# A two-layer transformer kernel: the order of work between attention stretches set per engine by a list scheduler

## The diff under test

Each item of a dense stretch now carries the name of one engine, and each engine goes through a list of its own (`Plan.of`). The lists come from `Weave`: every item's part on every engine is an operation with a duration, the operations it waits for, and, for transfers, a time to landing; the list scheduler takes at each step, of the operations that could start first on any engine, the one with the longest chain behind it. `mixture`, `tiles`, `closing` and `opening` state these operations; the fixed places are gone. The windows keep their order. The instructions of the items stay the same but for three things: the first item `up` of a mixture on PE now also does `routes_in` (the transposes of the route), which stood in `spread`; the wait for the copied route stays in `spread`; and DVE's `up` has one more wait (`hid_ready`).

```diff
@@ -123,14 +123,23 @@
 
     def add(self, *item):
         self.items.append(item)
+        self.only.append(None)
+
+    def of(self, engine):
+
+        return [item for item, who in zip(self.items, self.only) if who in (None, engine)]
 
     def in_ring(self, what, *how):
         self.ring.append(PAIRS[len(self.ring) % 2])
+        if what == "piece":
+            self.last_piece[how[0]] = len(self.ring)
         self.add(what, len(self.ring) - 1, *how)
 
     def put(self, *item):
         if item[0] in ("piece", "turn_max", "outputs", "front_turn", "front_logits"):
             self.in_ring(*item)
+        elif item[0] == "gate":
+            self.gate(*item[1:])
...
-    def mixture(self, b, which, beside=()):
-
-        todo = [[] for _ in range(4 * 2 * CHUNKS[which])]
-        for at, item in beside:
-            todo[min(int(at), len(todo) - 1)].append(item)
-        for n in range(2 * CHUNKS[which]):
-            for part, what in enumerate(("gate", "up", "spread", "down")):
-                if what == "gate":
-                    self.gate(b, which, n)
-                elif what != "down":
-                    self.add(what, b, which, n)
-                elif n:
-                    self.add("down", b, which, n - 1)
-                    if n - 1 == CHUNKS[which] - 1:
-                        self.add("mixed", b, which, 0)
-                for item in todo[4 * n + part]:
-                    self.put(*item)
-        self.add("down", b, which, 2 * CHUNKS[which] - 1)
-        self.add("mixed", b, which, 1)
...
+class Weave:
+
+
+    def __init__(self):
+        self.ops, self.end, self.free, self.placed = [], {}, {}, {}
+        self.todo = {engine: [] for engine in ("PE", "ACT", "DVE", "POOL", "SP")}
+
+    def op(self, engine, item, took, *after, lands=0.0):
+
+        self.ops.append((engine, item, took, [k for k in after if k is not None], lands))
+        self.todo[engine].append(len(self.ops) - 1)
+        return len(self.ops) - 1
+
+    def heads(self):
+
+        for k in [k for todo in self.todo.values() for k in todo]:
+            engine, item, took, after, lands = self.ops[k]
+            if all(d in self.end for d in after):
+                yield max([0.0] + [self.end[d] + self.ops[d][4] + (LAT if self.ops[d][0] != engine else 0.06) for d in after]), k
+
+    def place(self, plan, k, at):
+        engine, item, took, after, lands = self.ops[k]
+        self.end[k] = at + took
+        self.todo[engine].remove(k)
+        if item not in self.placed:
+            plan.put(*item)
+            self.placed[item] = plan.items.pop()
+            plan.only.pop()
+        plan.items.append(self.placed[item])
+        plan.only.append(engine)
+        return self.end[k]
+
+    def run(self, plan):
+
+        ops, tail = self.ops, [0.0] * len(self.ops)
+        for k in reversed(range(len(ops))):
+            tail[k] += ops[k][2] + ops[k][4]
+            for d in ops[k][3]:
+                tail[d] = max(tail[d], tail[k] + LAT)
+        while len(self.end) < len(ops):
+            heads = [(max(at, self.free.get(ops[k][0], 0.0)), k) for at, k in self.heads()]
+            first = min(heads)[0]
+            _, k = max((tail[k], -k) for at, k in heads if at <= first + 0.1)
+            start = next(at for at, n in heads if n == -k)
+            self.free[ops[-k][0]] = self.place(plan, -k, start)
+
+
-FRONT_TILES = ["encode"] + [f"{what}{t}" for t in range(T) for what in ("scores", "turn_p", "values")]
-BEFORE = ["moments", "normal0", "normal1", "var_c", "turn", "q", "k", "first_parts", "c", "v", "second_parts", "third_parts",
-          "v_c", "qk_c", "rotate0", "rotate1", "rotate2", "turn_c", "parts_c0", "parts_c1", "parts_c2"]
-AFTER = ["turn_c", "up", "res0", "res1", "moments", "normal0", "normal1", "turn_t", "logits", "shift", "weights",
-         "top0", "top1", "top2", "top3", "top4", "turn_h", "project", "bias", "join"]
...
+    def tiles(w, b):
+
+        def do(engine, stage, took, *after):
+            return w.op(engine, ("front", b, stage), took, *after)
+        used = do("ACT", "encode", 1.1, do("PE", "encode", 2.0))
         out = []
-        for stage, place in zip(BEFORE, BEFORE_AT):
-            out.append((place, ("before", b, stage)))
-            if stage == "third_parts":
-                out += [(place, ("parts_out", b, 0)), (place, ("stack_in", PER * b)), (place, ("stack_in", PER * b + 1)), (place, ("stage_v", PER * b))]
-        out += [(BEFORE_AT[-1] + 1, ("parts_out", b, 1)), (BEFORE_AT[-1] + 1, ("stack_in", PER * b + 2))]
-        pieces = PIECES[0]
-        lo, hi = 53, 117
-        out += [(lo + i * (hi - lo) / len(pieces), ("piece", PER * b, i)) for i in range(len(pieces))]
-        out += [(hi, ("maxima", PER * b)), (hi + 1, ("turn_max", PER * b)), (hi + 1, ("max_rows", PER * b))]
-        return sorted(out, key=lambda pair: pair[0])
+        for t in range(T):
+            top = do("DVE", f"scores{t}", 0.15 + 0.13 * (t + 1), do("PE", f"scores{t}", 0.1 + 0.24 * (t + 1), used))
+            p = do("ACT", f"scores{t}", 0.45 + 0.115 * (t + 1), top)
+            turned = do("ACT", f"turn_p{t}", 0.18 + 0.115 * (t + 1), do("PE", f"turn_p{t}", 0.12 * (t + 1), p))
+            used = do("DVE", f"values{t}", 0.65, do("PE", f"values{t}", 0.25 * (t + 1), turned))
+            out.append(used)
+        return out
+
+    def mixture(w, b, which, xT, routed, halves, freed=(), mixed=None):
+
+        gates, ups, taken, scaled, hids, downs = [], [], [], [], [], []
+        steps, out = 2 * CHUNKS[which], []
+        for n in range(steps + 1):
+            if n < steps:
+                def do(engine, what, took, *after):
+                    return w.op(engine, (what, b, which, n), took, *after)
+                at = do("PE", "gate", 0.88, last(taken), last(ups), xT if n == 0 else None, *(freed if n == 0 else ()))
+                gates.append(do("ACT", "gate", 0.6, at, last(scaled, 2), last(gates)))
+                ups.append(do("PE", "up", 1.9 if n == 0 else 0.88, at, last(scaled), routed if n == 0 else None, mixed if n == 0 else None))
+                scaled.append(do("DVE", "up", 0.7 if which else 1.4, gates[-1], ups[-1], last(scaled), last(hids, 2)))
+                taken.append(gates[-1] if which else scaled[-1])
+                at = ups[-1]
+                if n == 0:
+                    at = do("ACT", "up", 1.1, ups[-1])
+                if which == 0 or n % 2 == 0:
+                    at = do("PE", "spread", 0.3, at, last(hids))
+                elif n % 2:
+                    at = do("PE", "spread", 0.0, at)
+                hids.append(do("DVE", "spread", 0.7, scaled[-1], at, last(downs), last(hids)))
+            if n:
+                downs.append(w.op("PE", ("down", b, which, n - 1), 1.05, hids[n - 1], last(out), last(downs)))
+                if n in (CHUNKS[which], steps):
+                    half = n // CHUNKS[which] - 1
+                    out.append(w.op("DVE", ("mixed", b, which, half), 0.7 if which else 1.5, downs[-1], halves[half]))
+                    if which:
+                        w.op("SP", ("mixed", b, 1, half), 0.45, out[-1])
+        return out, (taken[-1], scaled[-1], hids[-1], out[-1])
+
+    def closing(w, b):
+
+        def do(engine, stage, took, *after):
+            return w.op(engine, ("after", b, stage), took, *after)
+        c = do("ACT", "turn_c", 1.3, do("PE", "turn_c", 0.9))
+        up = do("PE", "up", 1.3, c)
+        res = chain(w, "after", b, "DVE", (("res0", 1.6), ("res1", 1.6)), up)
+        var = do("ACT", "moments", 2.9, do("DVE", "moments", 1.3, res))
+        norm = chain(w, "after", b, "DVE", (("normal0", 1.3), ("normal1", 1.1)), var)
+        xT = do("ACT", "turn_t", 1.3, do("PE", "turn_t", 1.0, norm, res))
+        shift = do("DVE", "shift", 0.6, do("PE", "logits", 2.0, xT))
+        e = do("ACT", "shift", 0.3, shift)
+        turned = do("ACT", "turn_h", 1.1, do("PE", "turn_h", 1.0, shift))
+        routed = chain(w, "after", b, "DVE", (("weights", 0.8), ("top0", 0.9), ("top1", 1.0), ("top2", 0.9), ("top3", 1.2), ("top4", 1.6)), e)
+        project = do("DVE", "project", 1.3, do("PE", "project", 2.0, turned))
+        joined = chain(w, "after", b, "DVE", (("bias", 1.2), ("join", 1.2)), project)
+        return xT, routed, project, joined
+
+    def opening(w, b, mixed, project, tiled):
+
+        def do(engine, stage, took, *after):
+            return w.op(engine, ("before", b, stage), took, *after)
+        root = do("ACT", "moments", 2.3, do("DVE", "moments", 1.5, mixed))
+        n0 = do("DVE", "normal0", 2.0, root)
+        n1 = do("DVE", "normal1", 1.1, n0)
+        var = do("ACT", "var_c", 0.3, n0)
+        xT = do("ACT", "turn", 1.3, do("PE", "turn", 1.0, n1, project))
+        q = do("DVE", "q", 1.3, do("PE", "q", 2.0, xT, tiled))
+        k = do("ACT", "k", 1.3, do("PE", "k", 2.0, xT))
+        one = do("ACT", "first_parts", 2.0, q, k)
+        c = do("ACT", "c", 1.1, do("PE", "c", 2.0, k))
```

(118 more changed lines are left out.)

## The computation

```
x  = L0_attn_encoding                      # (4, 1024, 128), float32
xn = layernorm(x)
x  = x + attn0(xn, R) + moe0(xn)           # one causal head: softmax(xn R xn^T) xn
                                           # 16 experts of 64, top 2 (sigmoid), and a shared one
xn = layernorm(x)
x  = x + attn1(xn) + ffn1(xn)
# attn1: 16 heads of 8, full softmax over 1024 keys, output projection
# ffn1:  h = rmsnorm(xn); c = h @ w_down (128 -> 64); 16 heads of 4 with rotary, causal;
#        r = xn + heads @ w_up; 8 experts of 256, top 2 (softmax), on rmsnorm(r); r + sum
```

## Where the time went without the edit

| | |
|---|---|
| Time, median of 3 runs | 2246.97 us (2246.34 to 2249.02) |
| The profiled execution: its own time | 2252.58 us |
| Its span | 2250.8 us |
| Mean granted TensorE clock | 0.968 |
| PE (matmul) busy | 2073.5 us (92%) |
| DVE busy | 1566.1 us (70%) |
| ACT busy | 1218.3 us (54%) |
| Chain that ended last | PE 82%, DVE 10%, ACT 4%, issue 3% |

### Profiler output for the unedited kernel

The page is one execution under the profiler, slowest core; times in us unless marked ns, Lnnn a source line. Parts: engine busy times, 40 slices in busy tenths (PEclk is TensorE's granted clock), DMA queues, the critical chain, the costliest instruction groups (busy, mean ns, idle before and its releaser), DMA issues.

```text
span 2250.8 us, 33625 instructions
## 1 busy us (share of the span) xinstructions
PE 2073.5 (92%) x12004; PEld 958.7 (43%) x12088; DVE 1566.1 (70%) x2854; ACT 1218.3 (54%) x2329; POOL 127.6 (6%) x251
## 2 busy tenths in 40 slices
PE   5957999998999999998999999999899999999889
PEld 3621233435655323343656523333465632334355
DVE  5567887745679688673758888775566978877254
ACT  1232677774351667777343367777524256777722
POOL 2000001100000001100000000110000000110000
PEclk9966999999999999999999999999999999999989
DMA  4051100100042010100006010010003301010000
GB/s 152 1 146 23 29 15 25 30 2 1 1 130 44 6 29 17 38 16 2 1 18 156 6 29 15 25 30 2 1 1 102 72 6 29 16 29 17 1 1 10
DMA packets 46983, 71.75 MB, mean 32 GB/s; under 512 B 7968, under 2 KB 17120, under 8 KB 46432
## 3 DMA queue, kind: packets, MB, share of 16 engines
q1 hardware_dynamic: 46816, 69.61, 11.8%
HBM read 46.25 MB, written 22.54 MB: 31 GB/s over the span
## 4 chain that ended last, share of the span: by engine, by line
PE 82%; DVE 10%; ACT 4%; issue 3%; DMA 1%; POOL 1%; SPq 0%; DVEq 0%; ACTq 0%; POOLq 0%
PE ps L1407 18%; PE ps L1382 16%; PE ps L1351 15%; PE ps L1277 7%; PE ps L1285 7%; PE ps L1257 7%; DVE row_max L908 4%; PE ps L1417 2%; PE ps L1208 1%; ACT prob L1102 1%; PE ps L1196 1%; PE ps L1384 1%; PE ps L1177 1%; PE ps L1202 1%; DVE prob L813 1%
## 5 line engine op out<-in xcount | busy, mean ns | idle before, releaser
L1102 ACT ACTIVATE prob<-ps 128x512 f32<-128x512 f32 (+3 forms) x1792 | 864.9, 555 | 346.9 <-PE ps L1382 258.4
L908 DVE TENSOR_REDUCE row_max<-ps 128x1 f32<-128x1024 f32 x512 | 606.6, 1219 | 102.7 <-PE ps L1351 102.1
L1382 PE MATMUL ps<-q_stack,k_stack 96*128 96x512 bf16 (+4 forms) x1760 | 544.4, 363 | 33.3 <-ACT prob L1102 18.5
L1351 PE MATMUL ps<-k_stack,q_stack 96*128 96x512 bf16 (+4 forms) x1740 | 521.8, 371 | 26.1 <-DVE row_max L908 12.7
L905 DVE CUSTOM_DVE_ANT_0 tmp<-ps,const_b 128x128 f32<-128x128 f32 (+7 forms) x512 | 371.7, 756 | 131.4 <-PE ps L1351 118.1
L1407 PE MATMUL ps<-prob,v_ones 128*32 128x512 f32 (+3 forms) x3584 | 437.2, 560 | 2.8 <-ACT prob L1102 2.2
L1382 PEld LDWEIGHTS ps<-q_stack,k_stack 96*128 96x128 bf16 (+1 forms) x1792 | 172.8, 98 | 354.6 <-ACT prob L1102 223.4
L1351 PEld LDWEIGHTS ps<-k_stack,q_stack 96*128 96x128 bf16 (+1 forms) x1792 | 151.1, 99 | 380.0 <-issue 100.5
L1045 ACT ACTIVATE prob<-ps 128x512 f32<-128x512 f32 x128 | 76.4, 597 | 295.8 <-PE ps L1277 295.7
L1257 PEld LDWEIGHTS ps<-wd,prob 128*128 128x128 f32 (+1 forms) x1600 | 207.1, 192 | 56.7 <-issue 37.1
L1257 PE MATMUL ps<-wd,prob 128*128 128x128 f32 (+1 forms) x1600 | 214.7, 277 | 5.3 <-DVE prob L813 5.3
(11 more groups left out here) (178 smaller groups left out, 1526.8 us busy)
## 6 DMA issues: line engine op xcount, KB each, us to landing
k_stack<-scratch_k SPq DMA_DIRECT2D x48, 256.0 KB, 6.5
q_stack<-scratch_q SPq DMA_DIRECT2D x48, 256.0 KB, 7.0
scratch_k<-tmp SPq DMA_DIRECT2D x36, 256.0 KB, 2.6
k_stack<-scratch_k SPq DMA_DIRECT2D x96, 64.0 KB, 2.2
q_stack<-scratch_q SPq DMA_DIRECT2D x96, 64.0 KB, 2.2
scratch_k<-tmp SPq DMA_DIRECT2D x36, 128.0 KB, 3.9
scratch_q<-tmp SPq DMA_DIRECT2D x12, 256.0 KB, 2.4
xx<-in_x SPq DMA_DIRECT2D x4, 512.0 KB, 4.1
```

The lines of the kernel that those rows point to most:

```text
L908: dve.tensor_reduce(nm[G % 2][:, t, j:j + 1], ring_pair(r)[:], AX_X, ALU.max).then_inc(s["ring_used"], 1)
L1102: act.activation(p_slot(v, j)[:, lo - at:hi - at], bank(UNIT_BANKS[u % 3])[:, 0:hi - lo], ACT.Exp, scale=SCALES[kind_of(G)]).then_inc(s["p ...
L1351: ins = pe.matmul(ring_pair(r)[:, lo:hi], queries(G, j)[:, t * P:(t + 1) * P], keys(G, j)[:, lo:hi], start=True, stop=True)
L1382: ins = pe.matmul(dst[:, 0:hi - lo], keys(G, j)[:, kc * P:(kc + 1) * P], queries(G, j)[:, lo:hi], start=True, stop=True)
```

## Expected

The prediction took TensorE to bound the kernel where the change acts, leaving only its idle time to win. Gains of 21 + 3 + 2 = 26 us took 2247 to about 2221 us, range 2200 to 2240 us.

## On the chip

Change in run time: -1.6%.

The changed kernel takes 2214.47 us (median of 4 runs, 2213.1 to 2220.59) against 2247.99 us (2246.34 to 2254.25) for the kernel before beside it: a ratio of 0.9844, 95% interval 0.9826 to 0.9863, 33.5 us less. The profiled execution took 2220.59 us, its span is 2218.7 us, and the spans differ by 32.1 us.

What follows compares the result with a forecast made beforehand.

Steps and rivals of the forecast that it cites:

- Bound by TensorE, so that only its idle time can be won: Three full dense stretches: PE busy 206.92, 205.61 and 206.21 of 220 us; only its idle time, 41 us together, can be won.
- Half of the idle time of three stretches, 21 us: Full dense stretches: the scheduler wins half of PE's idle time, 7 us in each of three, by removing waits.
- Earlier pieces and no stop behind POOL: Dense stretches: pieces start once stacks land, maxima are placed before windows; PE's 2.3 us behind POOL's split counts within 21 us.
- Batch 0, 2 us from a new order on VectorE in the lead-in: Batch 0's lead-in, without a mixture beside it, bound by parts and transfers: reordering DVE gives perhaps 2 us.
- The windows stay as they are: Window stretches: no change forecast, no term in the sum.
- The last stretch, 3 us: After the last windows: heads' transpose and projection, and first gate and up, fill the 3.1 us behind routes; 3 us.
- The way to the other side: VectorE at 680 to 720 us: early pieces delay mixture's multiplies, PE loses 4 us more per stretch; 2259 us, slower 0.08.
- The sum: Whole kernel: 21 + 3 + 2 = 26 us, from 2247 to about 2221 us.

## Looking back

### Why the prediction was right, and where its steps were off

**The main cause.** The change takes idle time from TensorE (PE) in the dense stretches: 15.1 us of 220.6 us before, 7.3 us of 216.1 us after, in a stretch with the same matmuls. The stretch is shorter by only 4.5 us, since PE's busy time grew by 3.3 us at a lower granted clock (1.00 before, 0.98 after); the windows behind it were 3.1 us less busy (0.98 and 0.99). In each pair of a dense stretch and its windows PE's idle time falls by 7 us; in the pair beginning at 1061 us of the kernel before that is the whole difference (535.9 to 529.1 us). Most of it lies beside the layer-0 mixture. There PE idled for 7.6 us before and 1.4 us after, and with only the closing part, the tiles and the layer-0 mixture scheduled by the list scheduler the kernel took 2225.37 us against 2250.24 us (ratio 0.989), while with only the layer-1 mixture and the lead-in scheduled it took 2249.43 us (0.9995). The whole change gives 0.9844.

**Bound by TensorE, so that only its idle time can be won.** Right. The matmul busy time of the whole kernel is 2073.5 us before and 2071.2 us after. That no order goes below the busy time holds at one clock only: the same dense matmuls took 205.5 us at a granted clock of 1.00 and 208.8 us at 0.98.

**Half of the idle time of three stretches, 21 us.** The size is right: with each dense stretch taken up to the first exponential of the next windows, the idle time falls by 7.8 us in each of the three, 23 us; with the windows behind them it is 7 us each, the 21 us of the forecast. The reasons were half right. The waits behind the softmax of the tiles (3.1 us in the stretch from 1061 us) are gone, and they lie where the gain was found.

**Earlier pieces and no stop behind POOL.** This step failed as a source of time. The stop of 2.0 us did go, but other stops came for it. With the layer-1 mixture and the lead-in alone rescheduled, a wait of 2.0 us for the stacks to land took its place. PE's idle time fell by 4.5 us over the three stretches, and of that the time showed nothing (ratio 0.9995, interval 0.9978 to 1.0012). In the changed kernel the mixture's first `up` stands behind layer 1's norm, q and k, so PE stops for 3.33 us; the projections that follow take 6.01 us where they took two times 1.88 us. And ending the pieces three steps earlier by hand in the old order, with the split and the transpose moved along, made the kernel slower, 2259.93 us (ratio 1.0045). What a split with more time behind the last piece is worth by itself stays open.

**Batch 0, 2 us from a new order on VectorE in the lead-in.** The size was right for the place, but the larger gain was elsewhere. With the lead-in of batch 0 rescheduled, and its tiles and layer-0 mixture left as they were, its first exponential came at 200.9 us, against 204.7 and 203.0 us in two executions of the old order. With the tiles and the layer-0 mixture rescheduled and the lead-in left as it was, it came at 196.7 us, and with both at 196.7 us too, so the two don't add. Of these 8.0 us 2.7 us are left at the end of the first windows in the profiled execution, since its granted clock was 0.53 for 11 us there.

**The windows stay as they are.** Their order did, their time didn't: the three behind the full dense stretches fell by 3.5, 2.3 and 2.0 us, while PE's idle time in them rose by 0.7 to 0.9 us. The rest is busy time on the same matmuls, which the sum took as fixed.

**The last stretch, 3 us.** Right by the trace: 122.9 to 119.5 us, and the wait of 3.1 us behind the routes is gone. With that stretch alone put back the kernel had a ratio of 0.9858 instead of 0.9844, a difference that lies within the intervals.

**The way to the other side.** Forecast as pieces in front of the mixture's multiplies on VectorE. The changed kernel doesn't show it. Its 32 pieces begin 83 us before the windows instead of 70 us and are spread over 70 us instead of 56 us, which is the likely reason, though no run tests it alone. That tighter pieces cost time is shown: packed into 13 steps instead of 16 they cost 9.7 us (2250.24 to 2259.93 us). But PE did not wait for the mixture's multiplies there. Of the 2.5 us that it idled for more in a stretch, 1.5 us were behind row maxima, and the stop behind the split was 0.7 us longer.

**The sum, 26 us for 33.5 us.** What the sum left out is the clock. In the profiled executions, 32.1 us apart, the first full pair of a dense stretch and its windows fell by 12.6 us instead of 7, and 5.7 us of that are PE busy for less time on the same matmuls; the other terms come to 19.5 us where the sum has 19. Repeated runs of one kernel differ by more than that (2213.1 to 2220.59 us after, 2244.26 to 2256.4 us before), so part of the missing 7.5 us is of this kind, and how much is open.

**What the prediction did not ask: which part of the change does it.** The placement by itself does not keep the gain. With the scheduler's order made into one list that all engines follow, the kernel took 2256.64 us (ratio 1.0047). PE idled for 12.0 us in a dense stretch, so placement alone took 3.1 of the 7.8 us and the orders per engine the other 4.7 us. But PE was busy for 217.1 us, against 208.8 us in the changed kernel and 205.5 us in the kernel before, at a granted clock of 0.95. So what the one list lost is idle time and clock together; the trace is that of its slowest execution, and no run parts the two. With only the closing part, the tiles and the layer-0 mixture scheduled, one list kept seven tenths of the gain (0.9923 against 0.989). The Trainium skill, Trainium Architecture — The Big Picture, section "Inside one NeuronCore", states that each engine has an instruction stream of its own and that engines meet only at semaphores. The traces agree: the same items as one list for all engines cost PE 12.0 us of idle time in a dense stretch, and with a list for each engine 7.3 us.

### What to carry to other kernels

Where one engine bounds a stretch and its work is fixed, count its idle time and list its waits: that is what a new order can win directly. Here it won half of it. What the order does to the clock comes on top, either way. Try an order of its own for each engine, and measure it against one list: here the one list idled for 4.7 us more in a dense stretch. Before pulling work forward, ask what it will stand in front of: beside the layer-1 mixture here, stops that were scheduled away came back as others, and the granted clock was low behind the longest of them. And when one number is moved to test a stop, see what else it moves: here the split and the transpose went forward with the pieces, and the stop stayed.

### What the runs showed of the hardware that was not expected

The granted clock moves PE's busy time by as much as single stops do. At 1143 to 1149 us of the changed kernel PE ran eight 512-column float32 matmul instructions in 6.01 us, behind stops of 3.33, 0.31 and 0.69 us; in 1130 to 1150 us the granted clock was 0.83, that is part of it at the lower level of 1.2 GHz. In the one-list kernel the same place, with a stop of 4.60 us, has 0.83 over 60 us.

The clock also fell where PE had only stood for short times. Busy us at a like place of window stretches, 44 to 52 us and then 52 to 60 us behind the first exponential of the kernel before:

```profile
1325.60:1333.60 8.00, 6.42 (x39) 1.98 (x35) 7.38 (x9) 2.21 (x3) 1.82 (x7) 1.00 0.82 171
1334.00:1342.00 8.00, 7.38 (x20) 2.15 (x20) 6.54 (x7) 3.38 (x7) 0.00 (x0) 0.57 0.11 19
```

The like place in the changed kernel, and at last the first windows of the changed kernel:

```profile
1305.80:1313.80 8.00, 6.42 (x39) 1.98 (x35) 7.38 (x9) 2.21 (x3) 1.81 (x7) 1.00 0.84 179
1313.00:1321.00 8.00, 6.34 (x29) 1.61 (x28) 7.99 (x8) 4.09 (x8) 0.00 (x0) 1.00 0.23 43
253.00:264.00 11.00, 10.75 (x30) 3.09 (x31) 6.95 (x6) 4.97 (x10) 0.00 (x0) 0.53 0.01 2
```

The order of the windows is the same in both kernels, and in the 8 us ahead PE is busy for 6.42 us in both, at a granted clock of 1.00. Yet one goes on at 0.57 and the other at 1.00, and the first windows of the changed kernel drop to 0.53 near the same place. The Trainium skill, TensorE: Matmul & The Clock Gate, section "What's actually happening", states that the gate follows how busy the array has been of late. Behind the stop of 3.33 us the trace agrees. What sent these window places to 0.57 or to 1.00 is open: PE's busy time just ahead doesn't tell them apart. So a few us of the difference between two executions can be clock that the order didn't set.
